# A split-precision product over 20 pairs of feature tiles: eight seven-product pairs, three low parts by an accumulating DMA, 34 warm-ups, one final pair

## The chip, the core and the metric

The kernel runs on one core of one Trainium2 chip. The metric is the device time of one execution in microseconds, the median of several runs. TensorE is called PE, VectorE DVE, ScalarE ACT, GpSimd POOL and SyncE SP, as in the profile.

## The reference

White and black features (512 x 5120 each) go through one input layer with the same weights, the two results are joined, clipped, and pass three small layers:

```python
out1 = white_features @ w_in.T + b_in        # 512 x 256
out2 = black_features @ w_in.T + b_in        # 512 x 256
x = clip(concatenate([out1, out2], axis=1), 0, 1)
x = clip(x @ w_h1.T + b_h1, 0, 1)            # 512 x 32
x = clip(x @ w_h2.T + b_h2, 0, 1)            # 512 x 32
return x @ w_out.T + b_out                   # 512 x 1
```

All data is 32-bit float. Nearly all the work is the contraction over 5120 features.

## The kernel before

The host lays the arrays side by side as `features`, 5120 rows of 1280 words: 256 of the weights, 512 of white, 512 of black. Two neighbouring rows of a partition make a *pair*: 128 partitions x 2 tiles x 1280 words, 1280 KB. There are 20 pairs; `KINDS` (L26) gives the kind of each.

**High and low parts.** Each word is split in two. ACT copies a raw tile to the type fp32r, which rounds: the high part (`high_part`, L200). DVE subtracts the high part from the raw word: the low part (`low_part`, L236). A product is then three matmuls: high x high, high x low, low x high.

**Plain pair (P).** Each of its two tiles is multiplied into four banks `x_acc0..3` (white and black, each with two halves of 128 hidden units): 4 blocks x 3 matmuls x 2 tiles = 24 matmuls of 512 columns (`tile`, L348, and `product`, L341).

**Seven-product pair (S).** The pair is taken as a 2x2 by 2x2 block product and done with seven products in Strassen's manner (`strassen_pair`, L379): 7 x 3 = 21 matmuls. For it DVE makes six sums of raw blocks in the buffer `sums` (L275 to L287), ACT writes the high parts of the plain blocks (L224) and of the sums (L227, L229), and DVE the low parts of both (L293, L296, L299). PE does six matmuls of plain blocks first, then waits for the sums' high and low parts (L396, L397) and does fifteen. Four further banks, q1, q5, q6 and q7, hold four of the products; they are combined into the `x_acc` banks at the end.

**Buffers.** Four raw slots (pair p uses slot p mod 4) and six slots for high and low parts; a P pair takes one of the six, an S pair two. `slots_free_at` (L83) gives how many pairs PE must have used before a pair may write its slots; ACT (L217) and DVE (L259, L290) wait for that. There is one buffer `sums`.

**Queues and order.** SP issues all large loads in order of pairs; from pair 4 on it waits until the pair four before has been read by DVE (L182 to L190). The first pair is loaded in parts, pair 1 by tile, pairs 2 and 3 each as a whole (L175). ACT and DVE go through the pairs in order, each one queue. PE begins with 26 warm-up matmuls on constants (L408), then pairs 0 and 1 by half tiles (`early_tile`), then pairs in order to the last S pair.

**The end.** The pair behind the last S pair is the *middle* pair: PE finishes bank after bank with it (L442 to L448). Meanwhile ACT copies q1 (L232), DVE makes sums of the q banks (L311 to L317) and adds them and the bias into each `x_acc` bank (`join`, L303). Then the final pairs (two, L27) are multiplied into the joined banks one bank after the other, DVE clips each bank (L330), and the small layers follow (L454, L476, L479). DVE comes to these joins only behind the low parts of all pairs.

## Time and profile before

| | |
|---|---|
| median of 3 runs | 119.64 us (119.62 to 119.82) |
| the profiled execution | 119.47 us, its span 117.7 us |
| PE busy | 112.3 us (95%), 526 matmuls |
| DVE busy | 98.4 us (84%) |
| ACT busy | 61.0 us (52%) |
| DMA | 26.44 MB, 225 GB/s over the span |

The span is from the first to the last instruction; 1.8 us lie around it. The busy tenths of an engine are in 40 slices of 2.94 us. Matmuls are pipelined: a matmul of 512 columns lasts 0.39 us in the records while the next one starts 0.23 us behind it, so the pace is read from the starts, or from a stretch of the chain of waits divided by its count. In the timeline's rows, neighbouring instructions of one kind are merged (x4), and the bracket says how long the engine was idle before and what released it.

### The profile page before, as it was taken

What the parts mean: (1) busy time and instruction counts of PE and PEld (TensorE: products, weight loads), DVE (VectorE), ACT (ScalarE), POOL (GpSimd) and SP (SyncE); (2) the same over time, 40 slices, a digit from 0 to 9 for tenths busy, and PEclk for the clock granted to TensorE, in tenths of its full rate; (3) what the DMA queues carried; (4) which work ended last, traced back from release to release, by engine and by line L of the source; (5) the groups of instructions that cost most, each with busy time, mean ns of one, the idle gap of its engine ahead of it and who ended that gap; (6) DMA issues with size and microseconds to landing.
All of it is one profiled execution on the core that took longest, in us unless ns stands there. A gap on an engine that the chain in (4) does not pass through costs nothing.

```text
span 117.7 us, 1338 instructions
## 1 busy us (share of the span) xinstructions
PE 112.3 (95%) x526; PEld 92.2 (78%) x526; DVE 98.4 (84%) x115; ACT 61.0 (52%) x59; POOL 0.2 (0%) x4
## 2 busy tenths in 40 slices
PE   7799999969999999999999999999999999999981
PEld 7678888848888888888888888888888888888850
DVE  0658399999999999999999999999999979932232
ACT  4457574997069509990398069760999120000000
POOL 0000000000000000000000000000000000000000
PEclk9999999999999999999999999999999999999999
DMA  3999999995995857658978395849800000000000
GB/s 65 422 409 416 435 373 427 428 428 223 369 428 153 376 146 299 230 224 278 421 237 338 97 369 139 354 121 425 348 0 0 0 0 0 0 6 0 0 0 1
DMA packets 3910, 26.44 MB, mean 225 GB/s; under 512 B 700, under 2 KB 960, under 8 KB 1600
## 3 DMA queue, kind: packets, MB, share of 16 engines
q1 hardware_dynamic: 3760, 26.22, 57.6%
q10 hardware_dynamic: 144, 0.13, 0.3%
q8 instruction: 4, 0.07, 0.2%
q14 instruction: 2, 0.02, 0.0%
HBM read 26.35 MB, written 0.00 MB: 224 GB/s over the span
## 4 chain that ended last, share of the span: by engine, by line
PE 76%; DVE 9%; DMA 8%; SPq 2%; issue 2%; ACT 1%
PE x_acc L345 51%; PE q L384 14%; PE x_acc L384 10%; DMA raw<-features 8%; DVE lo L237 3%; DVE lo L296 1%; SPq L174 1%; PE q L454 1%; ACT hi L201 1%; DVE lo L299 1%; DVE sums L278 1%; SPq L171 1%; DVE sums L287 1%; DVE sums L283 1%; PE q L476 0%
## 5 line engine op out<-in xcount | busy, mean ns | idle before, releaser
L237 DVE TENSOR_TENSOR lo<-raw,hi 128x1280 fp32r<-128x1280 f32 (+5 forms) x45 | 53.9, 1246 | 3.7 <-ACT hi L201 3.7
L201 ACT ACTIVATE hi<-raw 128x1280 fp32r<-128x1280 f32 (+5 forms) x45 | 45.1, 1067 | 7.1 <-DMA raw<-features 6.5
L345 PE MATMUL x_acc<-lo,hi 128*128 128x512 f32 x112 | 36.9, 394 | 0.0
L345 PE MATMUL x_acc<-hi 128*128 128x512 f32 (+1 forms) x114 | 34.2, 395 | 0.9 <-ACT hi L201 0.9
L345 PE MATMUL x_acc<-hi,lo 128*128 128x512 f32 x112 | 34.0, 396 | 0.0
L345 PEld LDWEIGHTS x_acc<-hi 128*128 128x128 f32 x114 | 21.9, 195 | 5.5 <-DVE hi L241 1.1
L345 PEld LDWEIGHTS x_acc<-hi,lo 128*128 128x128 f32 x112 | 21.5, 193 | 4.4
L345 PEld LDWEIGHTS x_acc<-lo,hi 128*128 128x128 f32 x112 | 21.4, 191 | 4.5
L227 ACT ACTIVATE hi<-sums 128x1536 fp32r<-128x1536 f32 x6 | 8.9, 1491 | 23.0 <-DVE sums L285 23.0
L296 DVE TENSOR_TENSOR lo<-sums,hi 128x1536 fp32r<-128x1536 f32 x6 | 10.5, 1747 | 0.0
L330 DVE TENSOR_SCALAR x_act<-x_acc 128x256 f32<-128x256 f32 x8 | 3.0, 420 | 7.3 <-PE x_acc L345 7.3
L384 PE MATMUL q<-hi 128*128 128x512 f32 x24 | 7.5, 393 | 1.0 <-DVE lo L299 1.0
L384 PE MATMUL q<-lo,hi 128*128 128x512 f32 x24 | 7.4, 389 | 0.0
L384 PE MATMUL q<-hi,lo 128*128 128x512 f32 x24 | 7.4, 389 | 0.0
L278 DVE TENSOR_TENSOR sums<-raw 128x1024 f32<-128x1024 f32 x6 | 7.3, 1215 | 0.0
L299 DVE TENSOR_TENSOR lo<-sums,hi 128x1024 fp32r<-128x1024 f32 x6 | 7.3, 1214 | 0.0
L229 ACT ACTIVATE hi<-sums 128x1024 fp32r<-128x1024 f32 x6 | 6.3, 1042 | 0.0
L384 PEld LDWEIGHTS q<-hi 128*128 128x128 f32 x24 | 4.4, 188 | 2.2 <-issue 1.3
L384 PE MATMUL x_acc<-hi 128*128 128x512 f32 x18 | 6.0, 389 | 0.0
L384 PE MATMUL x_acc<-hi,lo 128*128 128x512 f32 x18 | 6.0, 389 | 0.0
L384 PE MATMUL x_acc<-lo,hi 128*128 128x512 f32 x18 | 6.0, 389 | 0.0
L384 PEld LDWEIGHTS q<-hi,lo 128*128 128x128 f32 x24 | 4.5, 188 | 0.9
(34 smaller groups left out, 47.7 us busy)
## 6 DMA issues: line engine op xcount, KB each, us to landing
raw<-features SPq DMA_DIRECT2D x18, 1280.0 KB, 5.6
raw<-features SPq DMA_DIRECT2D x3, 640.0 KB, 6.3
raw<-features SPq DMA_DIRECT2D x2, 256.0 KB, 3.4
par<-params SPq DMA_DIRECT2D x1, 131.0 KB, 12.5
raw<-features ACTq DMA_DIRECT2D x1, 128.0 KB, 3.4
h_bias<-bias_rows SPq DMA_DIRECT2D x2, 0.5 KB
y_bias<-bias_rows SPq DMA_DIRECT2D x1, 0.0 KB
out<-y SPq DMA_DIRECT2D x1, 2.0 KB
```

Of the source, the lines that this page charges most:

```text
L171: sp.dma_start(raw[0][:, cols], pair_dram[0, :, cols]).then_inc(first_loaded[part], 16)
L174: sp.dma_start(raw[p][:, at(t, ALL)], pair_dram[p, :, at(t, ALL)]).then_inc(tile_loaded[n - 1], 16)
L201: act.activation(hi[s][:, cols], raw[r][:, cols], ACT.Copy).then_inc(signal, 1)
L227: act.activation(hi[summed][:, SUMS[0]], sums[:, SUMS[0]], ACT.Copy).then_inc(sums_hi, 1)
L229: act.activation(hi[summed][:, SUMS[1]], sums[:, SUMS[1]], ACT.Copy).then_inc(sums_hi, 1)
L237: dve.tensor_tensor(lo[s][:, cols], raw[r][:, cols], hi[s][:, cols].bitcast(F32), ALU.subtract).then_inc(signal, 1)
L278: dve.tensor_tensor(sums[:, D1.start:D3.stop].rearrange("p (u v) -> p u v", u=2), b11_b22, b12_twice, ALU.add).then_inc(sums_made, 1)
L296: dve.tensor_tensor(lo[summed][:, SUMS[0]], sums[:, SUMS[0]], hi[summed][:, SUMS[0]].bitcast(F32), ALU.subtract).then_inc(sums_lo, 1)
L299: dve.tensor_tensor(lo[summed][:, SUMS[1]], sums[:, SUMS[1]], hi[summed][:, SUMS[1]].bitcast(F32), ALU.subtract).then_inc(sums_lo, 1)
L330: dve.tensor_scalar(x_act[:, b, cols], x_acc[b][:, cols], 0.0, 1.0, ALU.max, ALU.min).then_inc(x_ready, 1)
L345: return pe.matmul(x_acc[b][:, cols], w_part[s][:, at(t, slice(half * P, (half + 1) * P))], x_part[s][:, at(t, x_cols)], start=start, stop ...
L384: return pe.matmul(bank[:, :], w_part[w_slot][:, w], x_part[x_slot][:, x], start=start, stop=stop, skip_group_check=True)
```

## The change

- `KINDS` becomes `PPPPSPPSDSPSDSSDSSPP`: eight S pairs (4, 7, 9, 11, 13, 14, 16, 17) in place of six (3, 6, 8, 11, 13, 16), and three pairs of a new kind D (8, 12, 15). The first S pair is 4 in place of 3, the last 17 in place of 16.
- A D pair is multiplied as a plain one. Its low part isn't made by DVE: ACT writes the high part, and then the negated raw words rounded in the same way (scale -1) into the low slot. A DMA from GpSimd's queue reads the raw tile again from DRAM and adds it into the low slot, which leaves raw minus high. There is one such DMA per tile, 640 KB, six in all. The one for a tile waits for ACT's negation, and for the same tile's DMA of the D pair before. PE waits for the DMA ahead of its first low product of that tile.
- The raw slot of a D pair is given back when ACT has done both negations.
- Pairs 2 and 3 are loaded by tile, and ACT waits for each tile.
- From pair 6 on, DVE makes the low part of a P pair in one instruction of 2560 columns instead of two (`BY_TILE`).
- 34 warm-up matmuls in place of 26.
- One final pair in place of two: pair 18 is the middle pair, 19 the final one.

```diff
--- before.py
+++ after.py
@@ -13,18 +13,19 @@
 TC = 2
 RAW_SLOTS = 4
 PART_SLOTS = 6
-WARM_UP_MATMULS = 26
-KINDS = "PPPSPPSPSPPSPSPPSPPP"
-FINAL_PAIRS = 2
+WARM_UP_MATMULS = 34
+BY_TILE = 6
+KINDS = "PPPPSPPSDSPSDSSDSSPP"
+FINAL_PAIRS = 1
 def columns(*sizes):
@@ -73,7 +74,7 @@
     strassen = [p for p in range(pairs) if KINDS[p] == "S"]
     first_s, last_s = strassen[0], strassen[-1]
     middle = last_s + 1
-    assert first_s >= EARLY and pairs - FINAL_PAIRS == middle + 1
+    assert first_s >= RAW_SLOTS and pairs - FINAL_PAIRS == middle + 1
     part_slots, taken = [], 0
     for kind in KINDS:
         need = 2 if kind == "S" else 1
@@ -83,11 +84,18 @@
     slots_free_at = [max([q + 1 for q in range(p) if set(part_slots[q]) & set(part_slots[p])], default=0)
                      for p in range(pairs)]
-    def tiles_split(p, t):
+    def tiles_hi(p, t):
+        return TC * (KINDS[EARLY:p].count("P") + KINDS[EARLY:p].count("D")) + t + 1
+    def tiles_lo(p, t):
         return TC * KINDS[EARLY:p].count("P") + t + 1
+    def tiles_by_dma(p, t):
+        return TC * KINDS[EARLY:p].count("D") + t + 1
     def loads(p):
-        return 16 * len([q for q in range(EARLY, p + 1) if q % RAW_SLOTS == p % RAW_SLOTS])
+        return 16 * (p // RAW_SLOTS)
     pair_dram = features.rearrange("(c p t) n -> c p (t n)", p=P, t=TC)
     out_dram = out.rearrange("(j n) o -> j (n o)", j=quarters)
@@ -126,7 +134,7 @@
         h1_acc, h2_acc, y_acc = q1, q5, q6
         first_loaded = [sem(f"first_loaded{i}") for i in range(len(FIRST_PARTS))]
-        tile_loaded = [sem(f"tile_loaded{n}") for n in range(1, EARLY * TC)]
+        tile_loaded = [sem(f"tile_loaded{n}") for n in range(1, RAW_SLOTS * TC)]
         pair_loaded = [sem(f"pair_loaded{s}") for s in range(RAW_SLOTS)]
         params_loaded = sem("params_loaded")
         biases_loaded = sem("biases_loaded")
@@ -137,6 +145,8 @@
         early_lo = sem("early_lo")
         hi_ready = sem("hi_ready")
         lo_ready = sem("lo_ready")
+        minus_hi = sem("minus_hi")
+        lo_by_dma = [sem(f"lo_by_dma{t}") for t in range(TC)]
         plain_hi = sem("plain_hi")
         plain_lo = sem("plain_lo")
         sums_hi = sem("sums_hi")
@@ -169,11 +179,9 @@
             for part in (0, 2):
                 cols = FIRST_PARTS[part]
                 sp.dma_start(raw[0][:, cols], pair_dram[0, :, cols]).then_inc(first_loaded[part], 16)
-            for n in range(1, EARLY * TC):
+            for n in range(1, RAW_SLOTS * TC):
                 p, t = divmod(n, TC)
                 sp.dma_start(raw[p][:, at(t, ALL)], pair_dram[p, :, at(t, ALL)]).then_inc(tile_loaded[n - 1], 16)
-            for p in range(EARLY, RAW_SLOTS):
-                sp.dma_start(raw[p][:, :], pair_dram[p]).then_inc(pair_loaded[p], 16)
             sp.dma_start(par[:, :], params).then_inc(params_loaded, 16)
             sp.dma_start(h1_bias[:, :], bias_rows[0, 0:P].rearrange("(p c) -> p c", c=1)).then_inc(biases_loaded, 16)
             sp.dma_start(h2_bias[:, :], bias_rows[0, P:2 * P].rearrange("(p c) -> p c", c=1)).then_inc(biases_loaded, 16)
@@ -184,7 +192,9 @@
                 if p - RAW_SLOTS < EARLY:
                     sp.wait_ge(early_lo, 2 * ((p - RAW_SLOTS) * TC + 1))
                 elif KINDS[p - RAW_SLOTS] == "P":
-                    sp.wait_ge(lo_ready, tiles_split(p - RAW_SLOTS, TC - 1))
+                    sp.wait_ge(lo_ready, tiles_lo(p - RAW_SLOTS, TC - 1))
+                elif KINDS[p - RAW_SLOTS] == "D":
+                    sp.wait_ge(minus_hi, tiles_by_dma(p - RAW_SLOTS, TC - 1))
                 else:
                     sp.wait_ge(plain_lo, 2 * strassen.index(p - RAW_SLOTS) + 2)
                 sp.dma_start(raw[s][:, :], pair_dram[p]).then_inc(pair_loaded[s], 16)
@@ -212,12 +222,18 @@
             for p in range(EARLY, pairs):
                 r = p % RAW_SLOTS
-                act.wait_ge(pair_loaded[r], loads(p))
+                if p >= RAW_SLOTS:
+                    act.wait_ge(pair_loaded[r], loads(p))
                 if slots_free_at[p]:
                     act.wait_ge(pairs_used, slots_free_at[p])
-                if KINDS[p] == "P":
+                if KINDS[p] in "PD":
                     for t in range(TC):
+                        if p < RAW_SLOTS:
+                            act.wait_ge(tile_loaded[p * TC + t - 1], 16)
                         high_part(part_slots[p][0], r, at(t, ALL), hi_ready)
+                        if KINDS[p] == "D":
+                            act.activation(lo[part_slots[p][0]][:, at(t, ALL)], raw[r][:, at(t, ALL)], ACT.Copy,
+                                           scale=-1.0).then_inc(minus_hi, 1)
                 else:
                     plain, summed = part_slots[p]
                     made = 6 * strassen.index(p)
@@ -233,9 +249,9 @@
         @block.vector
         def _(dve):
-            def low_part(s, r, cols, signal):
+            def low_part(s, r, cols, signal, n=1):
                 dve.tensor_tensor(lo[s][:, cols], raw[r][:, cols], hi[s][:, cols].bitcast(F32),
-                                  ALU.subtract).then_inc(signal, 1)
+                                  ALU.subtract).then_inc(signal, n)
             dve.wait_ge(first_loaded[0], 16)
             dve.tensor_copy(hi[0][:, W], raw[0][:, W]).then_inc(first_w_hi, 1)
@@ -257,10 +273,14 @@
                 if KINDS[p] == "P":
                     if slots_free_at[p]:
                         dve.wait_ge(pairs_used, slots_free_at[p])
-                    for t in range(TC):
-                        dve.wait_ge(hi_ready, tiles_split(p, t))
-                        low_part(part_slots[p][0], r, at(t, ALL), lo_ready)
-                else:
+                    if p < BY_TILE:
+                        for t in range(TC):
+                            dve.wait_ge(hi_ready, tiles_hi(p, t))
+                            low_part(part_slots[p][0], r, at(t, ALL), lo_ready)
+                    else:
+                        dve.wait_ge(hi_ready, tiles_hi(p, TC - 1))
+                        low_part(part_slots[p][0], r, slice(0, pair_width), lo_ready, TC)
+                elif KINDS[p] == "S":
                     plain, summed = part_slots[p]
                     k = strassen.index(p)
                     made = 6 * k
@@ -336,6 +356,17 @@
             dve.tensor_scalar(y[:, :], y_acc[0:quarters, 0:P], y_bias[:, :], None,
                               ALU.add).then_inc(y_ready, 1)
+        @block.gpsimd
+        def _(pool):
+            for p in range(EARLY, pairs):
+                if KINDS[p] == "D":
+                    for t in range(TC):
+                        if "D" in KINDS[:p]:
+                            pool.wait_ge(lo_by_dma[t], 16 * KINDS[:p].count("D"))
+                        pool.wait_ge(minus_hi, tiles_by_dma(p, t))
+                        pool.dma_start(lo[part_slots[p][0]][:, at(t, ALL)], pair_dram[p, :, at(t, ALL)].bitcast(F32R),
+                                       accum_op=ALU.add).then_inc(lo_by_dma[t], 16)
         @block.tensor
         def _(pe):
             def product(b, w_part, x_part, p, t, cols=slice(0, batch), start=False, stop=False):
@@ -345,11 +376,14 @@
                 return pe.matmul(x_acc[b][:, cols], w_part[s][:, at(t, slice(half * P, (half + 1) * P))],
                                  x_part[s][:, at(t, x_cols)], start=start, stop=stop, skip_group_check=True)
-            def tile(p, t, stop=False):
-                pe.wait_ge(hi_ready, tiles_split(p, t))
+            def tile(p, t):
+                pe.wait_ge(hi_ready, tiles_hi(p, t))
                 for b in WHITE_BLOCKS + BLACK_BLOCKS:
                     product(b, hi, hi, p, t)
-                pe.wait_ge(lo_ready, tiles_split(p, t))
+                if KINDS[p] == "D":
+                    pe.wait_ge(lo_by_dma[t], 16 * (KINDS[:p].count("D") + 1))
+                else:
+                    pe.wait_ge(lo_ready, tiles_lo(p, t))
                 for b in WHITE_BLOCKS:
                     product(b, hi, lo, p, t)
                 for b in WHITE_BLOCKS + BLACK_BLOCKS:
@@ -432,15 +466,15 @@
             early_tile(1, 1).then_inc(pairs_used, 1)
             for p in range(EARLY, middle):
-                if KINDS[p] == "P":
+                if KINDS[p] in "PD":
                     tile(p, 0)
                     tile(p, 1).then_inc(pairs_used, 1)
                 else:
                     strassen_pair(p).then_inc(pairs_used, 1)
-            pe.wait_ge(hi_ready, tiles_split(middle, TC - 1))
-            pe.wait_ge(lo_ready, tiles_split(middle, TC - 1))
+            pe.wait_ge(hi_ready, tiles_hi(middle, TC - 1))
+            pe.wait_ge(lo_ready, tiles_lo(middle, TC - 1))
             for b in range(4):
                 for t in range(TC):
                     for w_part, x_part in ((hi, hi), (hi, lo), (lo, hi)):
@@ -456,8 +490,8 @@
                                          start=False, stop=(b == 3), skip_group_check=True)
                 return last
-            pe.wait_ge(hi_ready, tiles_split(pairs - 1, TC - 1))
-            pe.wait_ge(lo_ready, tiles_split(pairs - 1, TC - 1))
+            pe.wait_ge(hi_ready, tiles_hi(pairs - 1, TC - 1))
+            pe.wait_ge(lo_ready, tiles_lo(pairs - 1, TC - 1))
             for b in range(4):
                 pe.wait_ge(x_joined, b + 1)
                 tiles = [(p, t) for p in range(pairs - FINAL_PAIRS, pairs) for t in range(TC)]
```

## Rows read from the trace of the kernel before

**Rows 1.** The page: engines over the span, then busy tenths in 40 slices.
```profile
PE 112.3 (95%) x526; PEld 92.2 (78%) x526; DVE 98.4 (84%) x115; ACT 61.0 (52%) x59; POOL 0.2 (0%) x4
...
DVE  0658399999999999999999999999999979932232
...
PEclk9999999999999999999999999999999999999999
DMA  3999999995995857658978395849800000000000
GB/s 65 422 409 416 435 373 427 428 428 223 369 428 153 376 146 299 230 224 278 421 237 338 97 369 139 354 121 425 348 0 0 0 0 0 0 6 0 0 0 1
```

**Rows 2.** The chain that ended last: start us, us, what.
```profile
29.09 10.88 PE x_acc L345 x48
...
96.41 16.32 PE x_acc L345 x72
```

**Rows 3.** Timeline of PE: start us, us, engine, line, what, [idle before].
```profile
0.77 2.93 PE L409 MATMUL q<-const-bfloat16-1.0 128*128 128x128 bf16 x26 [0.77 <-PEq L511]
4.55 1.19 PE L345 MATMUL x_acc<-hi 128*128 128x256 f32 x4 [0.86 <-ACT hi L201]
...
8.10 0.63 PE L345 MATMUL x_acc<-hi 128*128 128x512 f32 x1
8.53 0.49 PE L345 MATMUL x_acc<-hi,lo 128*128 128x512 f32 x1
8.85 0.64 PE L345 MATMUL x_acc<-lo,hi 128*128 128x512 f32 x2
...
24.10 0.39 PE L384 MATMUL x_acc<-hi,lo 128*128 128x512 f32 x1
25.44 0.93 PE L384 MATMUL q<-hi 128*128 128x512 f32 x3 [0.96 <-DVE lo L299]
```

**Rows 4.** Timeline of DVE, the same columns.
```profile
7.14 1.56 DVE L237 TENSOR_TENSOR lo<-raw,hi 128x768 fp32r<-128x768 f32 x2 [1.10 <-ACT hi L201]
9.32 3.11 DVE L237 TENSOR_TENSOR lo<-raw,hi 128x768 fp32r<-128x768 f32 x4 [0.62 <-ACT hi L201]
14.38 2.90 DVE L237 TENSOR_TENSOR lo<-raw,hi 128x1280 fp32r<-128x1280 f32 x2 [1.95 <-ACT hi L201]
17.19 0.42 DVE L275 TENSOR_TENSOR sums<-raw 128x256 f32<-128x256 f32 x1
...
20.27 2.22 DVE L237 TENSOR_TENSOR lo<-raw,hi 128x128 fp32r<-128x128 f32 x2
...
25.21 5.69 DVE L237 TENSOR_TENSOR lo<-raw,hi 128x1280 fp32r<-128x1280 f32 x4
...
97.18 0.69 DVE L311 TENSOR_TENSOR sums<-q,sums 128x512 f32<-128x512 f32 x1 [0.93 <-ACT sums L232]
...
99.11 0.75 DVE L305 SCALAR_TENSOR_TENSOR x_acc<-sums,par,x_acc 128x512 f32<-128x512 f32 x1
...
100.48 2.16 DVE L305 SCALAR_TENSOR_TENSOR x_acc<-sums,par,x_acc 128x512 f32<-128x512 f32 x3
```

**Rows 5.** Timeline of ACT, the same columns.
```profile
9.99 1.37 ACT L201 ACTIVATE hi<-raw 128x768 fp32r<-128x768 f32 x2 [0.18 <-DMA raw<-features]
13.07 2.44 ACT L201 ACTIVATE hi<-raw 128x1280 fp32r<-128x1280 f32 x2 [1.72 <-DMA raw<-features]
16.20 1.91 ACT L201 ACTIVATE hi<-raw 128x128 fp32r<-128x128 f32 x2 [0.69 <-DMA raw<-features]
...
71.03 4.75 ACT L201 ACTIVATE hi<-raw 128x1280 fp32r<-128x1280 f32 x4
```

**Rows 6.** DMA issues from 8.6 to 9 us (pair 4): count, size, to landing.
```profile
raw<-features SPq DMA_DIRECT2D x1, 1280.0 KB, 11.0
```

**Rows 7.** DMA issues from 12 to 13 us (pair 5).
```profile
raw<-features SPq DMA_DIRECT2D x1, 1280.0 KB, 11.9
```

**Rows 8.** DMA issues from 70 to 90 us (the last three).
```profile
raw<-features SPq DMA_DIRECT2D x3, 1280.0 KB, 5.4
```

## The prediction

> **What bounds the kernel now.** I read the shares of the engines first: PE is busy 112.3 of 117.7 us, DVE shows nines from the fifth slice to the 33rd, the DMA engines are full in the first nine slices and partly free behind them [rows 1]. Which of the two full engines bounds is told by the chain of waits: behind the first seven-product pair it stays on PE to the end of the final products at 112.73, in steps of 10.88 us for 48 products, so 0.2267 us each [rows 2]. A plain pair is 24 products, 5.44 us, a seven-product pair 21 or 4.76 us. The timeline of PE shows what is not at that pace. From 4.55 to about 8.7 us products of 512 columns start every 0.43 us, the 1.2 GHz level; from 8.85 they run at the 2.4 GHz pace (the granted-clock row shows nines throughout [rows 1], so the spacing is the better witness). Before it lay 26 warm-ups, then a hole of 0.86 us [rows 3]. The second loss is one hole ahead of the fifteen summed products of pair 3: the last product before it should be over at 24.33, the next starts at 25.44, released by DVE. That is 1.11 us [rows 3].
>
> DVE: a plain pair costs 2.80 us (four tiles in 5.69, of which 0.08 overlaps what follows), a seven-product pair 8.02 us (17.19 to 25.21), of which the six sums take 3.08; from 14.38 no gap until 96.25, where it waits 0.93 us for the first join sum [rows 4]. So DVE is as full as PE, but runs ahead of it, and only at pair 3 behind it.
>
> **Products.** Two more pairs take 21 products in place of 24: 6 x 0.2267 = -1.36 us, all on PE's path.
>
> **The hole at pair 3.** The first seven-product pair becomes pair 4, so a plain pair (5.44 us of PE, 2.80 of DVE) is ahead of it. Loads of pairs 2 and 3 come by tile: tile (1,1) was there at 9.99, pair 2 at 13.07, pair 3 at 16.20 [rows 5], so tile (2,0) lands near 11.5 and DVE starts its low words near 12.8 in place of 14.38. It is done with pair 3 at 17.45 + 1.4 = 18.9 and then waits for pair 4, whose load is issued right behind 8.70 and takes 11.0 us, so 19.7 [rows 4, 6]. From 19.8: sums to 22.9, all eight steps to 27.8. PE, at today's pace, asks for them at 24.33 + 5.44 = 29.77: the hole goes, -1.11 us, with 1.9 us to spare.
>
> **34 warm-ups.** 26 took 2.93 us, so eight more are 0.9 us at most and end near 4.6, where the first product starts: no delay, and the hole of 0.86 us is nearly closed [rows 3]. Before, the pace doubled about 4.1 us after work resumed at 4.55. If the unbroken work from 0.77 counts alike, it doubles near 4.9. Between 4.9 and 8.7 PE did about nine products and would need half the time: up to -1.9 us. Data is there for that: tile (0,1)'s low words were ready by 8.70, PE would ask for the second half of them near 9.7 [rows 4]. Lower end: 0, the doubling stays at 8.7. I take -1.5. The Trainium skill, "TensorE: Matmul & The Clock Gate", Part 1, says that the rise depends on where the first matmul falls in a window that runs free of the kernel, so it may vary by run; by that rule the term lies anywhere between my two ends from run to run, and the trace, one execution, cannot say.
>
> **Does DVE keep up?** I carried each engine's queue forward with these durations. On DVE eight seven-product pairs are 64.2 us and seven plain ones from pair 2 on 19.6 (together 83.8), against 6 x 8.02 + 12 x 2.80 = 81.7 now: +2.1, less about 0.3 for four pairs whose two tiles become one instruction. Ends of DVE's work: pair 4 27.8, pair 6 33.3, pair 7 41.3, pair 9 49.9, pair 10 52.6, pair 11 60.6, pair 13 69.1, pair 14 77.2, pair 16 85.7, pair 17 93.7, pair 19 99.2. In three of these (9, 13, 16) I counted 0.4 to 0.5 us of waiting, since ScalarE comes to their plain words only behind the four instructions of the DMA pair ahead. PE, with the full 1.9 us of the clock, asks for the summed words at 27.9, 43.5 (pair 7), 53.7 (9), 63.9 (11), 74.1 (13), 78.9 (14), 89.1 (16) and 93.8 (17). Each is met, the first and the last by 0.1 us only. So the clock's gain is capped at about what I count, and any microsecond by which DVE's column slips comes back as one of PE at pair 17. This is why I take 1.5 and not 1.9. Slots: pair 17 needs pair 14 used (82.2), pair 16 pair 13 (77.5), pair 14 pair 11 (67.3). ScalarE and DVE come to them at 83.3, 79.0 and, for pair 14, 67.3 with DVE asking at 72: nothing late. Raw loads land 5.4 us after the issue once the first burst is over [rows 8], and each slot is given back 9 us or more before its next use. In the burst pair 5 lands at 12.43 + 11.9 = 24.3 [rows 4, 7], wanted at 24.7 by ScalarE; I put pair 6 at 27.4, and its high words at 29.8, which DVE wants at 30.6.
>
> **Negated parts and the accumulating DMA.** ScalarE does four passes of 1280 for such a pair, 4.75 us as in the row of four [rows 5], in place of two: +7.1 us for three pairs, on an engine that was busy 61.0 of 117.7 us [rows 1]. In its queue behind them wait the plain words of pairs 9, 13, 16 (counted). DVE is rid of these pairs. The raw slot goes back after the second negation, on SP's queue ahead of the loads of pairs 12, 16 and 19, all wanted over 10 us later. GpSimd has nothing else; its second DMA of a pair waits for ScalarE only. The new DMA reads 640 KB again, 3.9 MB more in all, 9.4 us of the DMA engines' time at the 420 GB/s of the full slices [rows 1]. No row shows an accumulating DMA. Lower bound: a plain 640 KB. The 1280 KB loads take 5.4 us (3.1 of transfer, 2.3 around it) [rows 8]; 640 KB less at 420 GB/s is 1.6 us less, so 3.8 us. Upper: it moves the words three times (DRAM, read of the tile, write), 3 x 1.55 + 2.3 = 7.0 us, and beside a raw load half as much again, about 10 us. I take 5.5 us, nearer to the plain row. Cover: the negation of pair 8's first tile is ready at 40.6 and PE asks at 47.8 (7.2 us); pair 12 60.2 and 68.2 (8.0), pair 15 76.6 and 83.2 (6.6); second tiles have 0.3 us more. So at 5.5 us the cost is nothing; at 10 us it is 3.5 us once and not three times, since a PE that is late once has more cover at the next pair. The Trainium skill, "SBUF — State Buffer", Who interferes with whom, warns that descriptors written by GpSimd starve while DVE holds the port that they share, though for a two-input tensor_tensor it infers that descriptor writing is free; by the first it would cost cover, by the second nothing, and no row here shows either.
>
> **One final pair.** Behind pair 17 come pair 18 (the middle) and 19 in place of 17, 18 and 19; the products are counted. The joins have a half of the cover. Today the first sum starts at 97.18, the first join ends at 99.86, the last near 102.6 [rows 4]. Now DVE comes to them at 99.2, behind pair 19's low words, two microseconds later: joins end 101.9, 103.2, 103.9 and 104.6. PE asks at 102.6, 104.0, 105.4 and 106.7: covered by 0.7 us at the first. Cost nothing; 0.5 to 1 us if DVE is a microsecond late. Behind the last product nothing changes.
>
> **Sum.** -1.36 - 1.11 - 1.5 = -3.97 us; I add 0.2 for DVE's thin margins at pairs 4 and 17. Profiled 119.47 (span 117.7) - 3.8 = 115.7; the median of the runs is 0.17 above it: 119.64 - 3.8 = 115.8 us.
>
> **Rivals.** (1) The doubling of the pace stays where it was, or moves by less than half. For: one trace only, and its cause is inferred from one hole. Against: the hole is closed. Terms left: 2.47 to 3.2; time 116.5 to 117.2. (2) The added words land late: 7.5 to 10 us in place of 5.5. For: nothing shows the speed, and the DMA engines are 60 to 80% full in mid-kernel slices [rows 1]. Against: 6.6 us of cover at the least. Cost 1 to 3.5 us at pair 15, which is where it decides: 116.8 to 119.3. (3) The slower side: an accumulating DMA of 640 KB needs over 10.3 us, so that all 3.8 us are eaten at pair 15's first tile; at 13 us it is 119.64 + 2.7 = 122.3. Point of decision: 640 KB at some 80 GB/s beside 2.3 us of latency. For: two DMAs of a pair queue behind each other and share engines with raw loads. Against: that is 2.7 times the plain time to landing. (4) DVE slows (port shared with GpSimd, or ScalarE later than counted) by 1 to 2 us, seen at pair 17 and at the joins: 116.8 to 117.8. (5) The change does not do what it says, as pair 4's load is the bound anyhow: PE would then wait at pair 4 until its words are there. With the clock early this is the 0.1 us margin; each microsecond of a later load is one of the time, and it is inside (4).
>
> **How the numbers follow.** Forecast 115.2 to 116.3: 0.42. Clock (1): 0.19. Late words (2): 0.12. DVE (4, 5): 0.10. Slower (3): 0.14, and 0.03 lies between, at no change. The range reaches from 115.0 (all of the clock and no margin lost) to 118.8 (most of (2)), leaving out (3) and the end of (2). A difference under 0.2% is about what a measurement of this kernel cannot tell from none. Faster 0.83, same 0.03, slower 0.14.
>
> **What would show it.** Right: products at 0.2267 us from before 6 us on; no hole of PE ahead of a summed product at pair 4; DVE without gaps from 20 to 99; the accumulating DMAs to landing under 6.5 us; 456 products of 512 columns in place of 462; final products over at 108.9. Wrong: PE waiting for the DMA in a pair of the kind D, for DVE at pair 17, for a join, or the half pace still there at 8 us. What would overturn it is the landing time of the accumulating DMA, and then the pace of DVE while GpSimd writes descriptors.

## The result, and the profile after

The changed kernel takes 125.5 us (125.23 to 126.34, 4 runs) against 119.73 us, a ratio of 1.048 (95% interval 1.0424 to 1.0537). The forecast was 115.8 us, 115.0 to 118.8. The profiled execution took 126.34 us with a span of 124.5. It is the longest of the four, with a mean granted clock of 0.972 where the others have 0.982 to 0.985: by that, an estimate, their stretch at half pace was shorter by some 2.7 us ((0.983 - 0.972) x 2 x 124), which gives 1.4 us back; they are 0.8 to 1.1 us shorter.

The page of the kernel after, the engines and the busy tenths in 40 slices of 3.11 us, then its DMA queues (packets, MB, share of the 16 engines' span); it answers to [rows 1]:

```profile
PE 113.5 (91%) x528; PEld 92.3 (74%) x528; DVE 101.3 (81%) x121; ACT 72.0 (58%) x69; POOL 5.5 (4%) x10
...
PE   7999999996999999535999999999997899999982
...
DVE  0659893999999999999990898599399999789552
...
PEclk9999999999999999995589999999999999999999
DMA  4999999999498899999958999549999000000000
...
q1 hardware_dynamic: 4048, 26.22, 53.7%
q0 software_dynamic: 864, 3.93, 17.0%
```

PE lost its nines at slice 10, from the 17th to the 19th and in the 31st and 32nd, and the granted clock fell to 0.5 around 57 us. The new queue q0 needs 17.0% of the engines' span for 3.93 MB, q1 53.7% for 26.22 MB. Per MB that is 5.4 us of all engines (0.170 x 124.5 / 3.93) against 2.55: an added byte holds the DMA engines 2.1 times as long as a loaded one. In all the additions took 21.2 us of the engines' time (0.170 x 124.5), where the prediction had 9.4.

The timeline of PE after, which answers to [rows 3]. "hi" rows are a tile's high products; the row behind them is its first low product:

```profile
4.65 0.87 PE L376 MATMUL x_acc<-hi 128*128 128x256 f32 x4
5.36 0.63 PE L376 MATMUL x_acc<-hi,lo 128*128 128x512 f32 x2
5.83 0.62 PE L376 MATMUL x_acc<-lo,hi 128*128 128x512 f32 x2
...
27.82 0.39 PE L418 MATMUL x_acc<-hi,lo 128*128 128x512 f32 x1
29.40 0.94 PE L418 MATMUL q<-hi 128*128 128x512 f32 x3 [1.19 <-DVE lo L319]
...
48.56 1.07 PE L376 MATMUL x_acc<-hi 128*128 128x512 f32 x4
51.09 0.73 PE L376 MATMUL x_acc<-lo,hi 128*128 128x512 f32 x2 [1.46 <-DMA lo<-features]
...
53.04 1.07 PE L376 MATMUL x_acc<-hi 128*128 128x512 f32 x4
57.35 1.22 PE L376 MATMUL x_acc<-lo,hi 128*128 128x512 f32 x2 [3.24 <-DMA lo<-features]
58.37 1.91 PE L376 MATMUL x_acc<-hi,lo 128*128 128x512 f32 x4
...
63.29 0.85 PE L418 MATMUL q<-hi 128*128 128x512 f32 x3
...
94.58 1.07 PE L376 MATMUL x_acc<-hi 128*128 128x512 f32 x4
97.07 0.73 PE L376 MATMUL x_acc<-lo,hi 128*128 128x512 f32 x2 [1.41 <-DMA lo<-features]
```

From these rows the way from 112.73 us (end of the last product before) to 119.57 (after) adds up:

| | us |
|---|---|
| 6 products fewer | -1.36 |
| old hole at pair 3 gone | -1.11 |
| full pace from the start (first tile over at 7.65, before 9.33) | -1.68 |
| new hole ahead of pair 4's summed products (28.05 to 29.40) | +1.35 |
| pair 8, first tile's words late (49.47 to 51.09) | +1.62 |
| pair 8, second tile's words late (53.95 to 57.35) | +3.40 |
| half pace behind it: 14 products in 5.94 us, not 3.17 | +2.77 |
| pair 15, second tile's words late (95.49 to 97.07) | +1.58 |
| sum | +6.57 of +6.84 |

Of the 0.27 left over, each of the two holds of some 1.6 us has a half: the six products behind it start over 1.50 and 1.49 us and not over 1.36.

The window of 57.3 to 63 us: length, busy us and count of PE, PEld, DVE, ACT, POOL, then the granted clock, DMA share, GB/s. The clock is at 0.50, the 1.2 GHz level. PE had done nothing for 3.4 us, and for 1.6 us shortly before:

```profile
57.30:63.00 5.70, 5.65 (x13) 4.51 (x14) 5.67 (x6) 3.46 (x4) 0.00 (x0) 0.50 1.02 426
```

### The profile page after: what moved, and what is told of

The parts are those of the page before. It is cut to its first block, busy times and chain, and to the rows that moved or that the text cites. A ratio compares the mean times of both kernels' runs of the same rounds, so it can differ in the third digit from the quotient of the medians.

```text
span 124.5 us, 1373 instructions
## 1 busy us (share of the span) xinstructions
PE 113.5 (91%) x528; PEld 92.3 (74%) x528; DVE 101.3 (81%) x121; ACT 72.0 (58%) x69; POOL 5.5 (4%) x10
## 3 DMA queue, kind: packets, MB, share of 16 engines
q1 hardware_dynamic: 4048, 26.22, 53.7%
q0 software_dynamic: 864, 3.93, 17.0%
## 4 chain that ended last, share of the span: by engine, by line
PE 43%; DMA 32%; ACT 11%; DVE 7%; issue 4%; SPq 1%; POOLq 0%; ACTq 0%
PE x_acc L376 22%; DMA lo<-features 19%; DMA raw<-features 14%; PE q L418 11%; PE x_acc L418 8%; ACT hi L211 5%; ACT lo L235 4%; DVE lo L253 2%; ACT hi L245 2%; ACT hi L243 1%; PE q L488 1%; DVE lo L319 1%; DVE sums L298 1%; DVE lo L316 1%; SPq L181 1%
## 5 line engine op out<-in xcount | busy, mean ns | idle before, releaser
L253 DVE TENSOR_TENSOR lo<-raw,hi 128x128 fp32r<-128x128 f32 (+6 forms) x35 | 44.2, 1298 | 10.2 <-ACT hi L211 9.9
L376 PE MATMUL x_acc<-hi,lo 128*128 128x512 f32 x96 | 28.8, 400 | 0.0
L376 PE MATMUL x_acc<-hi 128*128 128x512 f32 (+1 forms) x98 | 28.2, 387 | 0.1
L376 PEld LDWEIGHTS x_acc<-lo,hi 128*128 128x128 f32 x96 | 18.3, 193 | 11.0 <-DMA lo<-features 7.4
L376 PEld LDWEIGHTS x_acc<-hi,lo 128*128 128x128 f32 x96 | 18.5, 194 | 3.9
L376 PEld LDWEIGHTS x_acc<-hi 128*128 128x128 f32 x98 | 18.3, 190 | 4.0 <-DVE hi L257 0.3
L243 ACT ACTIVATE hi<-sums 128x1536 fp32r<-128x1536 f32 x8 | 11.9, 1482 | 12.3 <-DVE sums L305 12.3
L316 DVE TENSOR_TENSOR lo<-sums,hi 128x1536 fp32r<-128x1536 f32 x8 | 14.0, 1753 | 0.0
L418 PE MATMUL q<-lo,hi 128*128 128x512 f32 x32 | 10.1, 397 | 0.0
L367 POOL DMA_DIRECT2D lo<-features x6 | 5.3, 888 | 81.7 <-ACT lo L235 81.7
L418 PE MATMUL x_acc<-hi,lo 128*128 128x512 f32 x24 | 8.1, 390 | 0.0
L235 ACT ACTIVATE lo<-raw 128x1280 fp32r<-128x1280 f32 x6 | 7.6, 1259 | 0.0
```

The lines of the kernel that those rows point to most:

```text
L235: act.activation(lo[part_slots[p][0]][:, at(t, ALL)], raw[r][:, at(t, ALL)], ACT.Copy, scale=-1.0).then_inc(minus_hi, 1)
L243: act.activation(hi[summed][:, SUMS[0]], sums[:, SUMS[0]], ACT.Copy).then_inc(sums_hi, 1)
L253: dve.tensor_tensor(lo[s][:, cols], raw[r][:, cols], hi[s][:, cols].bitcast(F32), ALU.subtract).then_inc(signal, n)
L316: dve.tensor_tensor(lo[summed][:, SUMS[0]], sums[:, SUMS[0]], hi[summed][:, SUMS[0]].bitcast(F32), ALU.subtract).then_inc(sums_lo, 1)
L367: pool.dma_start(lo[part_slots[p][0]][:, at(t, ALL)], pair_dram[p, :, at(t, ALL)].bitcast(F32R), accum_op=ALU.add).then_inc(lo_by_dma[t], 16)
L376: return pe.matmul(x_acc[b][:, cols], w_part[s][:, at(t, slice(half * P, (half + 1) * P))], x_part[s][:, at(t, x_cols)], start=start, stop ...
```

## Experiments

All times are medians of four or more runs taken beside the kernel before, which gave 119.55 to 119.83 us in these series. Ratios are to that kernel, with a 95% interval. A *hold* is a wait of PE for data, measured between the start that was due at 0.2267 us a product and the start in the trace; the bracket of a row shows a little less.

### What an addition costs: copy in its place, and none at all

```diff
--- e1_plain_copy (from the changed kernel)
-    pool.dma_start(lo[...], pair_dram[...].bitcast(F32R), accum_op=ALU.add)
+    pool.dma_start(lo[...], pair_dram[...].bitcast(F32R))
```

> The six DMAs of GpSimd's queue copy the raw tile instead of adding it: same queue, bytes, places and waits, so the low parts of the three D pairs are left as raw words. Theory A (the addition itself holds the DMA engines about twice as long per byte: 17.0% of the span for 3.93 MB against 53.7% for 26.22 MB): to landing falls from 6.3 to 12.6 us to 4 to 7 us, PE holds for no D pair, the pace stays at 0.2267 us, and the time is about 9.4 us less than the changed kernel's, 116 to 117.5 us. Rival B (GpSimd's descriptor writing starves beside DVE): to landing stays at 8 us and more for the second tiles and the time stays over 122 us. Rival C (sharing with the raw loads alone): landing falls by under 2 us, time 121 to 123.

```diff
--- e10_free (from the changed kernel)
-        @block.gpsimd ... (all six additions)
-    pe.wait_ge(lo_by_dma[t], 16 * (KINDS[:p].count("D") + 1))
+    pe.wait_ge(minus_hi, tiles_by_dma(p, t))
```

> The changed kernel without its six additions: GpSimd issues nothing, PE takes a D tile's low part as ScalarE left it, negated, and waits for that. All else is the changed kernel, so this is what it would take if an addition cost nothing. If the rest of the forecast stands but for the later load of pair 4: -1.36 for products, -1.11 for the old hole, -1.68 for the early pace, +1.2 to 1.4 for the new hole ahead of pair 4's summed products, so 116.7 to 117.0, no hold of PE at pairs 16, 17 or a join. If DVE or ScalarE were short as well at pairs 14 to 17: 118 or more.

Copying takes 118.66 us (ratio 0.9921, 0.9889 to 0.9953), more than the 116 to 117.5 expected; nothing at all takes 117.21 us (0.9805, 0.9740 to 0.9870). Both kernels give wrong results, since they leave out the addition. So the six additions cost 125.5 - 117.21 = 8.3 us; 1.45 of it is what the same bytes cost as copies, 6.8 is the adding. The queues of e1's page:

```profile
q1 hardware_dynamic: 4048, 26.22, 59.0%
q0 software_dynamic: 864, 3.93, 9.1%
```

9.1% for the copied 3.93 MB, 17.0% for the added: theory A holds for the engines' time, and a byte copied on GpSimd's queue holds the engines about as long as a loaded one (2.70 us a MB against 2.62). The first copies of pairs 8, 12 and 15 landed after 6.3, 4.5 and 4.4 us, 1.9 to 2.4 us sooner than the additions in their places. Yet the second copies still took 8.7, 9.6 and 7.8 us, more than I expected (4 to 7), against 12.6, 12.1 and 10.4 us as additions, and PE was idle for 1.04 us at pair 8. Rival B falls for the adding's share, since the same queue beside the same DVE work lands sooner when it only copies; that descriptors have a part in what the copies take is neither shown nor ruled out. The waits on PE left in e10, its timeline:

```profile
29.79 0.94 PE L407 MATMUL q<-hi 128*128 128x512 f32 x3 [1.67 <-DVE lo L319]
```

That is the only row of e10 with a hole behind the warm-ups: no hold at pairs 16, 17 or a join. So with additions that cost nothing, DVE and ScalarE would have kept up with all the eight S pairs but the first.

### Who shares the DMA engines: loads held back

```diff
--- e3_hold_loads (from the changed kernel, ahead of SP's loads of pairs 12, 16, 19)
+    done = KINDS[:p].count("D") if KINDS[p - RAW_SLOTS] == "D" else 0
+    if done:
+        for t in range(TC):
+            sp.wait_ge(lo_by_dma[t], 16 * done)
```

> SP issues the load that takes a D pair's raw slot (pairs 12, 16, 19), and all behind it, only once both additions of that D pair have landed, so the second addition has the DMA engines nearly for itself. Theory A with sharing: the second addition of pair 8 lands 7.5 to 9 us after its issue instead of 12.6, PE's holds at pair 8 are 1.6 us and under 1 us, the half pace does not come, 119 to 121.5 us. If an addition is slow by itself, landing stays at 11 us or more and the time over 124 us.

The time rose to 132.01 us (1.1022, 1.0948 to 1.1096), far from the 119 to 121.5 expected: DVE waited 14.8 us for raw pair 16. The edit does more there than its expectation says: `done` counts the D pairs ahead of pair p, so the load of pair 16, which takes pair 12's slot, waited for the additions of pair 15, landed at 89.6 us, and not for those of pair 12, landed at 77.1. The time therefore says nothing of the additions; their landings do, and the last two ran with no load beside them. DMA of the changed kernel from 44.7 us, where pair 8's second addition is issued, to 57.3, where it lands; then of e3 over its last addition (82.4 to 89.6): packets, then queues, then issues (count, size, us to landing):

```profile
DMA packets 558, 3.78 MB, mean 300 GB/s; under 512 B 62, under 2 KB 62, under 8 KB 317
...
q0 software_dynamic: 287, 1.31, 53.7%
q1 hardware_dynamic: 269, 2.45, 48.4%
...
lo<-features POOLq DMA_DIRECT2D x1, 640.0 KB, 12.6
```

```profile
DMA packets 274, 1.24 MB, mean 172 GB/s; under 512 B 32, under 2 KB 32, under 8 KB 274
...
q0 software_dynamic: 274, 1.24, 89.9%
...
lo<-features POOLq DMA_DIRECT2D x1, 640.0 KB, 7.2
```

In the changed kernel the two queues split the engines' time about in half, 53.7% and 48.4%, and 640 KB took 12.6 us. Without loads beside it the addition took 7.2 us to land behind its forerunner, which had landed in 6.4. One addition is some 3.5 us of all engines (half of 0.170 x 124.5 / 3). Two at half share are 14 us; from the first issue at 42.4 to the second landing at 57.3 it was 14.9. At pair 8 of e3 they landed in 7.4 and 8.2 us, PE was held 0.4 us at the first tile and 0.3 at the second by its starts, and the pace did not halve. At pair 12 they took 10.1 and 11.3 us all the same: the loads of pairs 12 to 14, held back before, went out together near 55 us, that of pair 15 near 61, and q1 still had 80.8% of the engines' time from 65.75 to 68 us and 56.5% in the next two. So the additions there still shared the engines with loads issued before them. PE was idle for 1.0 and 0.55 us there.

### Earlier start, half the additions

```diff
--- e2_hoist (from the changed kernel, ScalarE's order in an S pair)
     for cols in PLAIN:
         high_part(plain, r, cols, plain_hi)
+    if KINDS[p + 1] == "D":
+        split_pair(p + 1)
     act.wait_ge(sums_made, made + 5)
```

> ScalarE does the four passes of a D pair behind the plain parts of the S pair ahead, where it stands idle for DVE's sums (4.7 us), instead of behind the summed parts. Same work, same DMAs. Theory A (the addition is slow, and late only because it is started 2.4 to 6 us before it is used up): it starts some 5 us earlier at pair 8, more at 12 and 15; PE's holds at the D pairs vanish or stay under 0.5 us, the pace never halves, 116.5 to 118 us. Rival (the addition is a load on the DMA engines that starves the raw loads whenever it runs): PE is then held for raw pairs or summed words instead, over 120 us.

Four runs lie between 118.8 and 125.53 us, none at the 116.5 to 118 expected, and no verdict is drawn on the time. The profiled execution is the longest of the four, so it shows how late the additions can be and not how late they are as a rule. In it pair 8's additions were issued at 36.57 and 38.89, 5.8 us earlier than in the changed kernel, and landed after 12.0 and 15.9 us, at 48.6 and 54.8, only 2.5 us earlier. PE was idle for 2.2 us there, and for 1.5 and 2.4 us at pair 12, with 2.9 us of work between the two; behind them the pace halved again, from some 80.5 to 84 us. The cause is again on the DMA engines, over 36.6 to 54.8 us:

```profile
DMA packets 798, 5.90 MB, mean 324 GB/s; under 512 B 94, under 2 KB 94, under 8 KB 350
...
q1 hardware_dynamic: 509, 4.58, 65.9%
q0 software_dynamic: 288, 1.31, 36.3%
```

q1 has two thirds of the time. In this execution the earlier start met the raw loads of pairs 9 to 12: pair 8's raw slot was given back earlier too, and so the load of pair 12 went out near 41 us and not near 44.5.

```diff
--- e8_half_d (from the changed kernel: the D pair's second tile)
+    dve.wait_ge(hi_ready, tiles_hi(p, 1))
+    low_part(part_slots[p][0], r, at(1, ALL), tile_lo)
```

ScalarE then negates, and GpSimd adds, only the first tile.

> The changed kernel with one addition for each D pair, the first tile's; DVE makes the second tile's low part (1.4 us more on DVE for each, 4.2 in all). Theory A (an addition needs about 3.5 us of all DMA engines and gets half of them while raw loads are queued, and the second one waits for the first): the first tile lands 6.3 to 9 us after its issue as before, the hold of 3.4 us at pair 8's second tile and the half pace behind it go, DVE is short at pairs 16 and 17 by up to 2 us: 119 to 121.5. If instead a fixed cost of GpSimd's queue is behind it, the first tiles' landing stays and the hold at pair 8 is as large as before, over 123.

121.57 us (1.015, 1.0099 to 1.0201), at the upper end of the 119 to 121.5 expected. The first tiles landed after 8.8, 6.7 and 6.5 us, as the first ones of the changed kernel (8.7, 6.8, 6.3). PE in e8:

```profile
29.92 0.93 PE L427 MATMUL q<-hi 128*128 128x512 f32 x3 [1.70 <-DVE lo L326]
...
51.71 0.72 PE L383 MATMUL x_acc<-lo,hi 128*128 128x512 f32 x2 [1.58 <-DMA lo<-features]
...
54.58 0.62 PE L383 MATMUL x_acc<-lo,hi 128*128 128x512 f32 x2
...
88.61 0.72 PE L383 MATMUL x_acc<-lo,hi 128*128 128x512 f32 x2 [1.23 <-DMA lo<-features]
...
100.63 0.93 PE L427 MATMUL q<-hi 128*128 128x512 f32 x3 [1.06 <-DVE lo L326]
```

The second tile of pair 8 is not held (54.58), the half pace is gone; what is left is 1.70 us at pair 4 (1.19 in the changed kernel), 1.58 and 1.23 us for first tiles, and 1.06 us for DVE at pair 17, as expected. So the second addition of a pair, which comes behind the first, was the largest part; the run takes away its bytes together with its queueing and cannot tell the two apart.

### The rest of the change, without D pairs

```diff
--- e4_no_d (from the changed kernel)
-KINDS = "PPPPSPPSDSPSDSSDSSPP"
+KINDS = "PPPPPSPPSPSPPSPSPSPP"
--- e5_no_d_s4
+KINDS = "PPPPSPPSPSPPSPPSPSPP"
--- e7_no_d_26, e12_no_d_42 (from e4_no_d)
-WARM_UP_MATMULS = 34
+WARM_UP_MATMULS = 26   (42)
```

> The changed kernel with no D pair and six S pairs at 5, 8, 10, 13, 15, 17 (KINDS PPPPPSPPSPSPPSPSPSPP): 34 warm-ups, pairs 2 and 3 by tile and one final pair stay. Products as in the kernel before (462). If only the additions went wrong and the other steps gain as forecast: the hole at the first S pair goes (-1.1 us) and the early pace gives -1.7 us, so 116.9 us, 116.4 to 117.5. If the warm-ups or the single final pair cost something: 118 us or more.

> As e4_no_d, but the six S pairs at 4, 7, 9, 12, 14, 17, so the first one is where the changed kernel has it. Pair 4's load landed at 21.1 us in the changed kernel and not at 19.7, so DVE's words for it are ready at 29.3 where PE asks at 28.1. If the load of pair 4 is what bounds there: a hole of 1.1 to 1.4 us ahead of the fifteen summed products and 118.2 us, 1.1 to 1.4 over e4_no_d. If pair 4's landing in the changed kernel was chance: no hole and 117.1 us.

> e4_no_d with 26 warm-ups. There no hole follows, so the whole price of the slow start shows: half pace until about 8.7 us and 1.7 us more than e4_no_d, 118.8 (118.4 to 119.1). If the hole of 0.9 us behind the warm-ups is not what keeps the pace low: no difference, 117.1.

> e4_no_d with 42 warm-ups: eight more than are needed to reach the first product, 0.45 to 0.9 us that stand ahead of it. If the pace doubles by unbroken work, the warm-ups themselves get fast at about 4.3 to 5 us and delay the first product by 0.5 to 0.7 us: 117.1 to 117.7, since PE is the bound from its first product on. Pair 4's load lands after 12 us or more if the fast pace or the count of warm-ups is behind it.

| | us | ratio (95%) | expected |
|---|---|---|---|
| e4: 34, first S pair 5 | 117.08 | 0.9776 (0.9733 to 0.9819) | 116.9 |
| e5: 34, first S pair 4 | 118.52 | 0.9881 (0.9819 to 0.9943) | 118.2 |
| e7: as e4, 26 | 118.60 | 0.9899 (0.9854 to 0.9944) | 118.8 |
| e12: as e4, 42 | 117.36 | 0.9792 (0.9760 to 0.9823) | 117.1 to 117.7 |

e4 is the fastest version with right results, 2.2% under the kernel before, though its interval overlaps with those of e12 and of e9 below. The early pace is worth 1.5 us (e7 to e4), and an S pair at 4 in place of 5 costs 1.4 us (e4 to e5), as much as expected of pair 4's late load. Eight more warm-ups cost 0.3 us by the medians, which the intervals of e4 and e12 do not tell from nothing. The profiled execution of e5 (119.48 us, the longest of its four) had two holes and not one:

```profile
9.16 1.26 PE L376 MATMUL x_acc<-hi 128*128 128x512 f32 x4 [1.18 <-ACT hi L211]
...
30.86 0.93 PE L418 MATMUL q<-hi 128*128 128x512 f32 x3 [0.91 <-DVE lo L319]
```

The second is that of pair 4. The first, at the start, was not expected, and how much it has in the median of 118.52 us is not known. The starts of PE in e7 and in e4, at the same place of the work:

```profile
4.49 1.19 PE L376 MATMUL x_acc<-hi 128*128 128x256 f32 x4 [0.79 <-ACT hi L211]
...
7.18 0.63 PE L376 MATMUL x_acc<-hi 128*128 128x512 f32 x1
7.61 0.63 PE L376 MATMUL x_acc<-hi,lo 128*128 128x512 f32 x1
8.04 0.63 PE L376 MATMUL x_acc<-hi 128*128 128x512 f32 x1
```

```profile
4.66 0.81 PE L376 MATMUL x_acc<-hi 128*128 128x256 f32 x4
...
6.23 0.40 PE L376 MATMUL x_acc<-hi 128*128 128x512 f32 x1
6.47 0.39 PE L376 MATMUL x_acc<-hi,lo 128*128 128x512 f32 x1
6.69 0.39 PE L376 MATMUL x_acc<-hi 128*128 128x512 f32 x1
```

0.43 us from product to product with 26 warm-ups, 0.23 with 34.

### Warm-ups where a hole follows

```diff
--- e6_before_34 (from the kernel before), e11_after_26 (from the changed kernel)
-WARM_UP_MATMULS = 26        -WARM_UP_MATMULS = 34
+WARM_UP_MATMULS = 34        +WARM_UP_MATMULS = 26
```

> The kernel before with 34 warm-ups and nothing else. If the early pace helps only where no later wait takes it back: products at 0.2267 us from about 5.4 us, PE reaches pair 3 1.7 us earlier, the hole there grows from 1.1 to 2.8 us, and the time stays at 119.6 (119.4 to 119.8). If the gain stays in the time: 118.0.

> The changed kernel with 26 warm-ups. In all kernels with 34, pair 4's load took 12.1 to 13.7 us to land, in both with 26 it took 11.0. If the warm-ups are what delays it: 11.0 here, words for pair 4 ready near 28.0, PE at half pace until 8.7 asks at 29.7, no hole, and PE goes on there at 29.7 against 29.4: 125.5 (125 to 126), so that in the changed kernel the eight warm-ups bring 0.3 us at most. If the later landing comes from somewhere else (loads by tile): 12.3 and a hole of 0 to 0.3 us.

e6: ratio 0.9982 (0.9936 to 1.0028), no difference. Its ten runs lie between 119.35 and 122.57 us, and the profiled one is the longest; that one has holes of 1.16 and 1.70 us at pair 3, and behind them the granted clock is 0.50 (25 to 31 us). e11: 125.73 us against 125.5, ratio 1.0402 (1.0358 to 1.0446) against 1.048 (1.0424 to 1.0537), so it is not slower than with 34. Eight warm-ups bring nothing where a wait for data follows; PE only arrives at it sooner. In e11's profile pair 4's hole is gone, pair 8's first tile is in time and its second is late by as much as in the changed kernel:

```profile
56.34 0.73 PE L376 MATMUL x_acc<-lo,hi 128*128 128x512 f32 x2 [3.34 <-DMA lo<-features]
...
61.23 0.86 PE L418 MATMUL q<-hi 128*128 128x512 f32 x3
```

Behind it 14 products took 4.89 us, 1.72 more than at full pace. So one hold of this length was enough for the half pace, and the half pace cost 1.7 us here and 2.77 in the changed kernel's profile.

### One D pair in a plan with room

```diff
--- e9_one_d (from e2_hoist)
+KINDS = "PPPPPSPPSDSPSPSPSSPP"
```

> Seven S pairs (5, 8, 10, 12, 14, 16, 17) and one D pair (9), whose four ScalarE passes stand behind pair 8's plain parts. Products are 3 fewer than in e4_no_d: 0.68 us. Two additions need 7 us of all DMA engines; beside raw loads, at half, up to 14 us. They start near 41 and 43.4, PE asks near 53.5 and 56.2: cover 12.5. If half the engines' time is what they get: held by 0 to 2 us, 116.6 to 118.5; if raw loads leave gaps: no hold, but DVE is 0.4 us or more late at pair 17: 116.4 to 117. Better than e4_no_d by more than 0.5 us would mean that one addition pays.

117.49 us (0.9831, 0.9810 to 0.9852): with three products fewer it is no faster than e4, and 0.4 us slower by the medians, though the intervals overlap. The additions landed after 8.6 and 12.5 us, just in time: one weight load waited 0.5 us for them, no product did. DVE was 1.40 us late at pair 17, where I had counted 0.4; it had been held 1.1 us once for summed high parts behind ScalarE's four extra passes. One hidden addition did not pay.

## Why the prediction was wrong

**The step that failed** is the price and the place of the accumulating DMA. I took 5.5 us to landing, "nearer to the plain row", and wrote that second tiles have 0.3 us more cover, as though the two additions of a pair ran beside each other. Measured: 6.3 to 8.7 us for the first, 10.4 to 12.6 for the second, and a cost of 8.3 us where my sum had nothing. Three things are in it: 2.1 times a copy's engine time, the second waiting for the first, and raw loads taking half of the engines' time or more. My upper end of 10 us had the first and a half of the third. Even a copy in the same place took 4.4 to 6.3 us for the first tile and 7.8 to 9.6 for the second (e1).

**"3.5 us once and not three times"** failed too. At pair 12 the late PE did have more cover: 13.6 us from the first issue at 64.21 to PE's asking at 77.81, in place of 8.0. At pair 15 it had little more, for ScalarE comes to it behind pair 14, whose slots PE frees. ACT and GpSimd's issues for pair 15 in the changed kernel:

```profile
70.15 1.05 ACT L245 ACTIVATE hi<-sums 128x1024 fp32r<-128x1024 f32 x1
77.16 1.91 ACT L211 ACTIVATE hi<-raw 128x128 fp32r<-128x128 f32 x2 [5.97 <-PE x_acc L418]
...
84.78 1.25 ACT L235 ACTIVATE lo<-raw 128x1280 fp32r<-128x1280 f32 x1
...
84.25 0.86 POOL L367 DMA_DIRECT2D lo<-features  x1 [16.86 <-ACT lo L235]
86.58 0.86 POOL L367 DMA_DIRECT2D lo<-features  x1 [1.46 <-ACT lo L235]
```

ScalarE waited 5.97 us for PE's use of pair 11, and pair 15's negations moved with it. PE asked at 92.77 and 95.49, so the cover was 8.5 and 8.9 us where I had 6.6 and 6.9: enough for the first addition (6.3 us), not for the second (10.4). And no rival had the half pace behind a hold, 2.77 us.

**The rival** on the slower side named the mechanism, with a chance of 0.14, but set its point at pair 15's first tile and at 10.3 us; it was decided at pair 8's second tile. Rival (1) did not come: the pace doubled by 5.4 us (two products from 5.36 to 5.83 above). In the ten profiles with 34 warm-ups it doubled between some 3.5 us (e8) and 5.9 us (e3: two products from 5.75 to 6.29), a spread of 2.4 us. In e8 it came inside the warm-ups, the last seven of which started every 0.06 us, the others every 0.11; the 34 took 3.34 us in place of 3.79:

```profile
0.78 3.34 PE L452 MATMUL q<-const-bfloat16-1.0 128*128 128x128 bf16 x34 [0.78 <-PEq L554]
```

Where it comes before the first product at 4.5 us it brings nothing more, as data is not there earlier. With 42 warm-ups (e12) the products were still at half pace until 6.2 us, later than in any of the ten. The Trainium skill ("TensorE: Matmul & The Clock Gate", Part 1) says that the point of the rise depends on where the first matmul falls in a window that runs free of the kernel, and that it varies by ±500 ns. The traces agree that it varies; the spread here is wider than that, and narrower than the 3.8 us between my two ends.

**Products** (-1.36), **the old hole** (-1.11) and **the early pace** (I took -1.5, measured -1.68, and 1.5 in e7 to e4) came as forecast. **Pair 4's load** was wrong by 1.4 us: I carried 11.0 us over from [rows 6], and it took 12.3, so DVE began at 21.14 and not 19.8. The 0.1 us of margin that I had named at pair 4 was the one that gave way; rival (5) had it. With free additions the kernel would be 117.21 us and not 115.8: this is the difference. **DVE's column and the single final pair** held: in e10 and e4 PE is not held by a join.

**DVE and GpSimd's descriptors**: the sums took DVE 1.22 us and the low parts of 1792 words 2.02 us, as before, and GpSimd's issue took 0.87 us. The changed kernel showed no slowing of DVE in them. That queue's wait for descriptors is not seen apart.

## What to carry to other kernels

Price a DMA by the time that it holds all engines, not by its landing alone, and add what is queued before and beside it. Here an adding DMA held the engines about twice as long as a copy, and while the loads' queue had work the second queue got 54% of the engines' time in one stretch and 36% in another. Starting the additions 5.8 us earlier brought the landing of pair 8's second one forward by 2.5 us only. Where PE is the bound, words that may be late belong behind a cover of their full shared time, since holds of some 3.4 us cost another 1.7 to 2.8 us in pace. Warm-ups paid here only where no wait for data followed them.

## What the runs showed that I had not expected

Pair 4's load, issued near 8.8 us in the same burst, took 11.0, 11.0 and 11.1 us to land in the three kernels with 26 warm-ups (before, e7, e11), and 12.1 to 13.7 us in the ten with 34 or 42 where it is issued at that time (after, e1 to e4, e6, e8, e9, e10, e12). In e5 it is issued only near 10.7 us, and took 11.9. Three pairs of kernels differ in the warm-ups alone (before and e6, e7 and e4, e11 and after), and in each the load landed 1.1 us or more later with 34, by one profile of each. In e7 and e4 the last tile before it was there at the same time (16.24 and 16.19 us), and from 12 to 20 us the DMA engines moved 411 and 406 GB/s. So the load is later with 34 warm-ups although its engines do as much; why, no run here tells. In the changed kernel this took back most of what the early pace gave, 1.35 us of 1.68.
